# A four-layer token mixer: the first steps reordered, the output bias moved to VectorE, row sums with 128 equal columns

## The diff under test

Four things are done. (1) In the first steps, operations are put in another order: the sigmoids of step 1 go ahead of the rows of chunk 2 (step 0 and 1 have a `sig` buffer each), Pool's root for chunk 3 comes first in its step 1, VectorE places and normalizes chunk 2 after the convolution of step 0, the splits of the first output weights and of the attention weights go to steps 1 and 2, and `phi` is made at the end of the 16 steps. (2) `bout` is added on VectorE and no longer on Pool. (3) The row sums multiply by 128 equal columns of ones where they took one. (4) On TensorE, warming matmuls stand beside the first transposes, the second pair of sums comes in the middle of the output product, and the one-column products for the next layer's bias (`pe_beta`) stand together. Behind Pool's `pool_rs(2)` the making of `iavg` and `avg` also moves; the root of the slots' norm (`rz1`) goes behind the 16 steps. The diff, cut, in the order Pool, VectorE, TensorE:

```diff
+SUMW = 128
-        ones = sb("ones", [P, 2])
+        ones = sb("ones", [P, SUMW])
...
...
-            pool_rs(2)
...
-                if i:
+                if i >= 2:
                     pool_rs(i + 2)
...
-                xx = X[:, TPC * c:TPC * (c + 1), :]
-                pl.tensor_tensor(xx, xx, bout[:].unsqueeze(1).broadcast_to([P, TPC, D]), ALU.add).then_inc(s["bou"], 1)
+                if i == 0:
+                    low_conv(0)
+                    pool_rs(2)
...
+                elif i == 1:
+                    pool_rs(3)
+                    pl.wait_ge(s["pl_nb"], 4)
+                    low_gate(0)
+                    low_conv(1)
+                    low_gate(1)
...
+            norm_first(0)
             dv.memset(lim[0:MQ, :, 1:], EXP_M20).then_inc(s["pl_ac"], 1)
...
-            norm_first(0)
             norm_first(1)
+            dve_hlo(dv, 0)
             low_w(dv, "z", 0)
-            dve_hlo(dv, 0)
-            norm_first(2)
-            low_w(dv, "o", 0)
...
-                if i <= STEPS:
+                if i == 0 or i == STEPS:
                     dve_hlo(dv, i + 1)
                 if i == 0:
-                    dv.wait_ge(s["pl_f"], 6)
-                    dv.tensor_scalar(slots1[:], slots1[:], rz1[:, 1:2], RD, ALU.mult, ALU.mult).then_inc(s["dv_phi"], 1)
+                    norm_first(2)
+                if i == 1:
                     place(3)
                     dv.wait_ge(s["init_x"], NC)
-                    dv.wait_ge(s["ac_aw"], 1)
-                    dv.tensor_tensor(awlo[:], awst[:], awhi[:].bitcast(F32), ALU.subtract).then_inc(s["dv_aw"], 1)
...
+                    xx = X[:, TPC * kc:TPC * (kc + 1), :]
+                    dv.tensor_tensor(xx, xx, bout[:].unsqueeze(1).broadcast_to([P, TPC, D]), ALU.add).then_inc(s["bou"], 1)
                     dv.wait_ge(s["ac_y"], k + 1)
...
                 if i:
                     dve_ln(dv, i + 2)
+                if 0 < i < STEPS:
+                    dve_hlo(dv, i + 1)
...
+            pe.wait_ge(s["init_x"], 1)
+            warm(12)
             pe_tr(pe, 0)
+            warm(3)
...
                 if i == 0:
-                    pe.wait_ge(s["dv_phi"], 2)
-                    for h in range(H2):
-                        r = pe.transpose(MM[3][:, h * NS:(h + 1) * NS], slots1[:, h * P:(h + 1) * P], ident[:])
-                    r.then_inc(s["pe_ph"], 1)
+                    warm(8)
+                    pe_tr(pe, 1)
+                    warm(6)
...
-                                r = pe.matmul(MM[3][:, t:t + 1], hc[0:PH[h], k % 2, h, t * P:(t + 1) * P], ones[0:PH[h], 0:1],
+                                r = pe.matmul(MM[3][:, SUMW * t:SUMW * (t + 1)], hc[0:PH[h], k % 2, h, t * P:(t + 1) * P], ones[0:PH[h], :],
                                               start=(h == 0), stop=(h == 1))
...
                     for t in range(TPC):
+                        if t == 2:
+                            sums((2, 3)).then_inc(s["pe_y"], 1)
...
-                    sums((2, 3)).then_inc(s["pe_y"], 1)
```

More of the change, by code:

```diff
@@ L76, in blocks @@
         keep["hf_at"] = at[0]
-        hf = sb("hf", [P, H2, CH])
+        sig1 = sb("sig1", [P, H2, CH])
         hlo = sb("hlo", [P, 2, CH], F32R)
@@ L105, in blocks @@
         uclo = sb("uclo", [P, 2, CH], F32R)
-        sig = sb("sig", [P, H2, CH])
+        sig = sb("sig", [P, H2, CH]), sig1
         sghi = sb("sghi", [P, 3, H2, CH], F32R)
@@ L199, in _ @@
             sp.dma_start(wst["u"][:], A["wu"][0]).then_inc(s["dw_u"], 16)
-            sp.wait_ge(s["gat0"], 16 * TPC)
+            sp.wait_ge(s["gat1"], 16 * TPC)
             for k in "zo":
                 sp.dma_start(wst[k][:], A["w" + k][0]).then_inc(s["dw_" + k], 16)
-            sp.wait_ge(s["gat1"], 16 * TPC)
             sp.dma_start(bout[:], A["bout"][0]).then_inc(s["dw_b"], 16)
@@ L305, in low_gate @@
                 hi, lo = sghi[:, i % 3], sglo[:, i % 3]
-                pl.tensor_tensor(lo, sig[:, 0, :], hi[:, 0, :].bitcast(F32), ALU.subtract).then_inc(s["dv_sglo"], 1)
+                pl.tensor_tensor(lo, sig[p][:, 0, :], hi[:, 0, :].bitcast(F32), ALU.subtract).then_inc(s["dv_sglo"], 1)
                 pl.wait_ge(s["dv_sglo"], 2 * i + 1)
-                pl.tensor_tensor(hi[DB:P, 1, :], sig[0:DB, 1, :], hi[0:DB, 1, :].bitcast(F32), ALU.subtract).then_inc(s["dv_sglo"], 1)
+                pl.tensor_tensor(hi[DB:P, 1, :], sig[p][0:DB, 1, :], hi[0:DB, 1, :].bitcast(F32), ALU.subtract).then_inc(s["dv_sglo"], 1)
                 pl.wait_ge(s["dv_sglo"], 2 * i + 2)
@@ L325, in _ @@
             for i in range(STEPS):
-                c, l, p = i % NC, i // NC, i % 2
-                if i:
+                if i == 0:
+                    low_conv(0)
+                    pool_rs(2)
+                    pl.memset(iavg[:, 0:P], 0.0).then_inc(s["pl_f"], 1)
+                    pl.wait_ge(s["pl_f"], 1)
+                    pl.affine_select(out=iavg[:, 0:P], in_=iavg[:, 0:P], compare_op=ALU.not_equal, fill=1.0, base=0,
+                                     pattern=[[-1, P]], channel_multiplier=1).then_inc(s["pl_f"], 1)
+                    pl.wait_ge(s["pl_f"], 2)
+                    avg = iavg[:, P:]
+                    pl.memset(avg, 1.0 / MN).then_inc(s["pl_f"], 1)
+                    pl.wait_ge(s["pl_f"], 3)
+                    pl.affine_select(out=avg, in_=avg, compare_op=ALU.is_ge, fill=0.0, base=0,
+                                     pattern=[[-MN, NS // MN]], channel_multiplier=1).then_inc(s["pl_f"], 1)
+                    pl.wait_ge(s["pl_f"], 4)
+                    pl.affine_select(out=avg, in_=avg, compare_op=ALU.is_ge, fill=0.0, base=MN - 1,
+                                     pattern=[[MN, NS // MN]], channel_multiplier=-1).then_inc(s["pl_f"], 1)
+                elif i == 1:
[4 more added lines that the diff above has]
+                    low_gate(1)
+                else:
                     low_gate(i)
                     low_conv(i)
[L330 to L334, removed]
-                xx = X[:, TPC * c:TPC * (c + 1), :]
-                pl.tensor_tensor(xx, xx, bout[:].unsqueeze(1).broadcast_to([P, TPC, D]), ALU.add).then_inc(s["bou"], 1)
+            pl.wait_ge(s["dv_phi"], LAYERS)
+            pl.tensor_tensor(rz1[:, 1:2], rz1[:, 0:1], mhalf[:, 0:1], ALU.pow).then_inc(s["pl_f"], 1)
             def clamp(a):
@@ L503, in _ @@
         def _(ac):
+            ac.wait_ge(s["pads"], 3)
+            ac.activation(spare[:], ones[:, 0:1], ACT.Sigmoid)
             ac.wait_ge(s["ld_c"], 16)
@@ L506, in _ @@
             act_ln(ac, 0)
+            ac.wait_ge(s["dv_zero"], 11)
+            act_hi(ac, 0)
             act_w(ac, "z", 0)
[L508 to L514, removed]
             for i in range(STEPS + 2):
@@ L532, in _ @@
                                       ).then_inc(s["ac_tap"], 1)
-                    if i >= 1:
-                        ac.wait_ge(s["dv_sglo"], 2 * i)
-                    ac.activation(sig[0:DB, 1, :], MM[1][P - DB:P, :], ACT.Sigmoid, bias=pc[P - DB:P, l, 0, UB + 1:UB + 2]
+                    if i < 2:
+                        if i:
+                            ac.wait_ge(s["ac_sig"], 2)
+                            ac.copy(sghi[:, 0], sig[0][:]).then_inc(s["ac_sghi"], 1)
+                        else:
+                            act_ln(ac, 1)
+                    else:
+                        ac.wait_ge(s["dv_sglo"], 2 * (i - 1))
+                    ac.activation(sig[p][0:DB, 1, :], MM[1][P - DB:P, :], ACT.Sigmoid, bias=pc[P - DB:P, l, 0, UB + 1:UB + 2]
                                   ).then_inc(s["ac_sig"], 1)
                     ac.wait_ge(s["pe_v"], i + 1)
-                    ac.activation(sig[:, 0, :], MM[2][:], ACT.Sigmoid, bias=pc[:, l, 0, UB + 2:UB + 3]).then_inc(s["ac_sig"], 1)
+                    ac.activation(sig[p][:, 0, :], MM[2][:], ACT.Sigmoid, bias=pc[:, l, 0, UB + 2:UB + 3]).then_inc(s["ac_sig"], 1)
+                    if i == 1:
+                        act_ln(ac, 2)
                 if i <= STEPS:
                     act_hi(ac, i + 1)
-                if i < STEPS:
+                if 0 < i < STEPS:
                     ac.wait_ge(s["ac_sig"], 2 * (i + 1))
@@ L544, in _ @@
                         ac.wait_ge(s["pe_o"], 2 * (i - 2))
-                    ac.copy(sghi[:, i % 3], sig[:]).then_inc(s["ac_sghi"], 1)
+                    ac.copy(sghi[:, i % 3], sig[p][:]).then_inc(s["ac_sghi"], 1)
                 if i == STEPS + 1:
@@ L553, in _ @@
                         ac.wait_ge(s["dv_x"], TPC * k)
-                    ac.copy(y[:], MM[3][:, 0:TPC]).then_inc(s["ac_y"], 1)
+                    ac.copy(y[:], MM[3][:, 0:SUMW * TPC:SUMW]).then_inc(s["ac_y"], 1)
                 if i < STEPS:
@@ L559, in _ @@
                     ac.copy(uchi[:, p], uc[:, p]).then_inc(s["ac_uchi"], 1)
+                if c == 2 and l + 1 < LAYERS:
+                    act_w(ac, "u", l + 1)
+                if c == 3 and l + 1 < LAYERS:
+                    act_w(ac, "z", l + 1)
```

(115 more changed lines are left out.)

## What the kernel has to compute

```python
x = embedding[tokens] + pos_enc[:S][None]          # B, S, D = 8, 256, 192
for l in range(4):
    h = layernorm(x, ln_g[l], ln_b[l])
    u, v = split(h @ Win[l].T + b_in[l])
    uc = causal_depthwise_conv4(u, convw[l], convb[l])
    decay = exp(-softplus(uc @ Wd[l].T + bd[l]))
    Bm, Cm = uc @ WB[l].T + bB[l], uc @ WC[l].T + bC[l]
    state[t] = state[t-1] * decay[t] + (uc * Bm)[t]
    y = sum(state * Cm, axis=-1)                   # one number per token
    x = x + ((y * sigmoid(v)) @ Wout[l].T + bout[l])
x = x + attention(layernorm(x))
x = x + mixture(layernorm(x))                      # its slots: phi = l2norm(slots1) * D**0.5
```

## The kernel as it stood

| what | value |
|---|---|
| median of 3 runs | 705.6 us (702.92 to 707.56) |
| the profiled execution | 703.5 us, span 701.8 us |
| busy, TensorE / VectorE / ScalarE / Pool | 89% / 64% / 53% / 41% |
| mean granted clock of TensorE | 0.978 of 2.4 GHz |
| chain that ended last, by engine | PE 61%, DVE 16%, ACT 9%, issue 6%, POOL 5%, DMA 2% |

### Its profile

The page is one execution under the profiler, slowest core; times in us unless marked ns, Lnnn a source line. Parts: engine busy times, 40 slices in busy tenths (PEclk is TensorE's granted clock), DMA queues, the critical chain, the costliest instruction groups (busy, mean ns, idle before and its releaser), DMA issues.

```text
span 701.8 us, 11800 instructions
## 1 busy us (share of the span) xinstructions
PE 627.6 (89%) x4212; PEld 542.8 (77%) x4212; DVE 449.4 (64%) x1067; ACT 373.5 (53%) x944; POOL 287.5 (41%) x286
## 2 busy tenths in 40 slices
PE   1468999999999999898888887988999999999997
PEld 1357877877888788787877787657777899999997
DVE  6698999898899888565866654455666233333334
ACT  1766765866676666256647787454655322222220
POOL 5886677667656666345644221121000011111110
PEclk9979999999999999798999999999999999999999
DMA  6600010002000000000002000254100599999973
GB/s 128 174 0 2 1 63 11 1 2 64 9 2 7 1 0 1 1 1 0 1 1 58 12 1 1 68 136 189 59 2 0 133 306 317 307 309 325 327 245 108
DMA packets 24066, 59.23 MB, mean 84 GB/s; under 512 B 5496, under 2 KB 13040, under 8 KB 24008
## 3 DMA queue, kind: packets, MB, share of 16 engines
q1 hardware_dynamic: 19616, 53.70, 23.9%
q0 software_dynamic: 4128, 4.57, 3.5%
q10 hardware_dynamic: 264, 0.20, 0.1%
HBM read 53.70 MB, written 1.57 MB: 79 GB/s over the span
## 4 chain that ended last, share of the span: by engine, by line
PE 61%; DVE 16%; ACT 9%; issue 6%; POOL 5%; DMA 2%; SPq 0%; ACTq 0%; DVEq 0%; POOLq 0%
PE mm L184 14%; PE mm L1784 8%; PE op L1802 7%; PE op L184 6%; PE mm L1790 5%; PE mm L949 4%; DVE uc L799 4%; ACT xn L395 2%; PE tp L896 2%; PE op L1770 2%; PE op L1772 2%; DVE YN L1530 1%; DVE hs L843 1%; DVE sl2T L1605 1%; PE mm L1698 1%
## 5 line engine op out<-in xcount | busy, mean ns | idle before, releaser
L1396 POOL DMA_DIRECT2D oall<-osb x30 | 20.8, 693 | 181.8 <-DVE osb L1618 181.8
L1626 DVE SCALAR_TENSOR_TENSOR ac<-mm,b1b,gl 128x128 f32<-128x128 f32 x128 | 36.0, 344 | 91.3 <-ACT gl L1493 91.3
L1493 ACT ACTIVATE gl<-mm,b1b 128x128 f32<-128x128 f32 x128 | 36.6, 368 | 97.6 <-PE mm L1790 97.6
L799 DVE SCALAR_TENSOR_TENSOR uc<-u,pc,uc 128x512 f32<-128x512 f32 (+1 forms) x96 | 76.3, 809 | 18.8 <-ACT uc L530 16.6
L184 PE MATMUL mm<-uchi,whi_z 128*128 128x512 f32 (+1 forms) x160 | 66.7, 417 | 3.0 <-ACT dec L569 3.0
L395 ACT ACTIVATE xn<-X,nb,rs 128x192 f32<-128x192 f32 x80 | 37.3, 538 | 58.7 <-POOL nb L268 58.7
L184 PE MATMUL mm<-uchi,wlo_z 128*128 128x512 f32 (+1 forms) x160 | 64.1, 401 | 0.0
L1784 PE MATMUL mm<-sl2T,w1b 128*128 128x128 f32 x512 | 62.5, 275 | 0.0
L1784 PEld LDWEIGHTS mm<-sl2T,w1b 128*128 128x128 f32 x512 | 61.2, 192 | 0.2
L306 POOL TENSOR_TENSOR sglo<-sig,sghi 128x512 fp32r<-128x512 f32 x16 | 24.1, 1508 | 65.8 <-ACT sghi L545 65.7
L1802 PE MATMUL op<-w2b,ac 128*128 128x192 f32 x256 | 50.2, 339 | 0.2 <-DVE ac L1626 0.2
(11 more groups left out here) (287 smaller groups left out, 1705.3 us busy)
## 6 DMA issues: line engine op xcount, KB each, us to landing
w1b<-w SPq DMA_DIRECT2D x32, 768.0 KB, 8.4
w2b<-w SPq DMA_DIRECT2D x32, 384.0 KB, 4.6
wsl<-wsl SPq DMA_DIRECT2D x8, 576.0 KB
b2b<-b SPq DMA_DIRECT2D x32, 96.0 KB, 6.4
oall<-osb POOLq DMA_DIRECT2D x30, 96.0 KB, 7.2
wst_z<-wz SPq DMA_DIRECT2D x4, 576.0 KB, 4.9
wst_u<-wu SPq DMA_DIRECT2D x4, 384.0 KB, 3.7
out<-X SPq DMA_DIRECT2D x8, 192.0 KB, 2.3
```

Of the source, the lines that this page charges most:

```text
L799: dv.scalar_tensor_tensor(out=o, in0=u[r, p, h, :, k:k + S], scalar=pc[r, l, h, W1 + k - 1:W1 + k], in1=o, op0=ALU.mult, op1=ALU.add).then ...
L1493: ac.activation(gl[:, n % 2, c, :], MM[2 * (n % 2) + 1][:, c * P:(c + 1) * P], ACT.Gelu_apprx_tanh, bias=b1b[:, k, HID // P + c:HID // P + ...
L1626: dv.scalar_tensor_tensor(out=ac2[:, n % 2, c, :], in0=MM[2 * (n % 2)][:, c * P:(c + 1) * P], scalar=b1b[:, k, c:c + 1], in1=gl[:, n % 2, ...
```

## On the chip

The edit cost 0.54% of the run time.

The changed kernel takes 707.5 us (median of 20 runs, 706.0 to 714.89) against 704.65 us before in the same runs: ratio 1.0054, 95% interval 1.0032 to 1.0076. It is half a per cent slower, and lies above the forecast range of 684 to 705. The profiled execution took 706.85 us, span 705.1 us. The ratios leave out slow runs, those more than 1.5% above the fastest of their kernel: two of the four runs of the last experiment, the traced one among them, and one of ten in two others.

What follows compares the result with a forecast made beforehand. The prediction took TensorE to bound the token mixer's steps, and waits over VectorE the start. It summed 9 (start) + 3 + 1 (sums, clock) - 1 (bout) = 12 us off 705.6, so 693.6 us, range 684 to 705.

Steps and rivals of the forecast that it cites:

- the start: Before and in the first steps: 4 us off before the first convolution, 2 for slots and transposes, 3 for shorter second-step work.
- the row sums: On TensorE, 128 columns instead of one: no cost expected, at best 3 us gained; 1 us likeliest, with clock activity near 290 us.
- the price of the add: bout on VectorE: one more operation of 0.97 us per step, part returning through shorter taps; 1 us charged in all.
- The rival named in the prediction: VectorE bounds all 16 steps, no tap shortens, 15.5 us eat the start's gain: 712 us; slower by over 1% given 0.12.
- The bound of the steps: Token mixer's pipeline, about 60 to 285 us: TensorE bounds it, 47.8 of 50 us busy, VectorE close behind with 45.0.
- The 1 us hoped for from the clock near 290 us: Wide sums give somewhat more TensorE activity where its clock fell near 290 us: 1 us gained in the likeliest case.

Runs made afterwards that it cites:

- the last experiment: Only the add of bout moved from Pool to VectorE, right ahead of the row update, in the kernel before: four runs, ratio 1.0183 (1.0093 to 1.0274).

## Looking back

### Why the prediction was wrong

The forecast was 12 us less than before; measured were 2.9 us more (707.5 against 704.65). That the kernel came out slower and not faster has its main cause in the add of `bout` on VectorE. With that add alone put back on Pool, and everything else as changed, the kernel took 701.7 us, 0.5% less than before, instead of 0.5% more; the add is 5.8 us by the medians, 7 us by the two ratios (0.9950 and 1.0054, whose intervals do not meet). This price is shown beside sums with 128 columns: with one-column sums in the new order the kernel took 704.6 us with the add on VectorE and 702.6 us with it on Pool, and the intervals overlap widely (0.9945 to 1.0028, 0.9933 to 1.0015). In the new order it is the two together that cost.

The add is not the whole miss. Without its charge the forecast's other terms come to 13 us, and the kernel with the add back on Pool gained about 3. So the larger part of the miss lies in the start, forecast at 9 us, and in the sum itself, which counts those 9 us, then 3 and 1 us for the row sums, where the prediction gives the 3 as their best case and the 1 as their likeliest. With the likeliest alone it is 9 + 1 - 1 = 9 us, 696.6 us, still below what was measured.

**The step that failed and made the change a loss: the price of the add.** The prediction rightly foresaw that VectorE would rise from 45.0 to about 48 us in 50 (it is 48.56), "as full as TensorE", and then charged 1 us for it. Part was to come back through shorter convolution taps, the six products of a step, once Pool had less to do. They did get shorter: from a mean of 862 ns with the add on Pool to 845 ns with it on VectorE in the new order, and from 809 to 766 ns in the old. But in the new order the scans, VectorE's longest operation, went from 2623 to 2885 ns, 4.2 us more over 16 scans against 1.6 us won at 96 taps. The eleven steps from the fourth scan to the fifteenth took 181.8 us with the add on VectorE and 176.8 us with it on Pool: 0.46 us a step, half of the add's 0.94. Another place for the add did not help there: moved later in VectorE's turn, the kernel took 711.1 us. The rival named in the prediction, that VectorE becomes the bound of all steps and each pays 0.97 us, came nearest, with about half its price; that VectorE and not TensorE, busy 49.2 of 50 us, ends these steps is read from the trace, where VectorE's step has no gap.

**The bound of the steps was misread.** The prediction took TensorE, 96% busy, as what bounds the steps before. It was a near tie. A loop ran from the row update over statistics, Pool's root and `nb` (the negated mean times the root), the normalized rows, the eviction of `u`, the convolution's input, the taps and the rows' low parts back to the row update, and in most steps its `nb` did not end before the scan did. From 60 to 250 us TensorE waited 6.6 us and the taps 12.0 us on this loop. The add alone, put into that loop in the old order, made the kernel 1.8% slower (interval 0.9 to 2.7%, runs of 712.2 to 724.1 us), with VectorE still waiting before its taps in nearly every step. TensorE was as close: wide sums alone, in the old order, made it 1.15% slower.

**The start: right in mechanism, mis-sized.** The prediction took 9 us off for putting the first convolution ahead of the third chunk's placing and other work behind the first steps, "nearly all on the path"; the first scan came 11.2 us earlier (44.79 us against 56.03). But part of that was work put off and not work saved. With `bout` back on Pool the first three steps from scan to scan still took 55.1 us against 49.1, and 5.6 us of the head start were left at the fourth scan; the eleven steps after it took another 0.5 us, the last step, at the border to the attention, 1.5, and what follows 0.7, so that 2.9 us reached the end. In the changed kernel VectorE does the low parts of the attention weights (1.47 us) and of the output weights between the first scans, which stood ahead of them before. In the third step its six taps take 8.4 us instead of 4.5, while Pool makes up its delayed low parts of two sigmoids; before, it was the second step's taps, ahead of the first scan, that took 7.8. Likewise TensorE's clock, at full or half speed, was down after the first scan (0.68 from 46 to 50 us, 0.62 from 66 to 70), where before it was down mostly ahead of it (0.50 to 0.65 from 34 to 46 us, 0.63 from 54 to 58). How the 6 us divide among these was not tried.

**The sums: a price from another matmul.** The prediction divided busy time by count, found 122 ns for 128 columns in the mixture and 157 ns for one column in the sums, and expected no cost. In the mixture 128 columns do take 118 ns a record from start to start; in the sums they take 196 ns, and one column 143. Why the sums are dearer than the mixture was not tried. Four matmuls of the sums, eight records, so went from 1.14 to 1.57 us: 0.43 us twice a step. In the old order that cost 8 us of the total, in the new order with the add on VectorE some 3 us by the medians (704.6 and 707.5 us). With `bout` on Pool, wide and narrow sums measure alike (701.7 and 702.6 us, ratios to before of 0.9950 and 0.9974 with overlapping intervals), so that "no cost" held there, by luck and not for the reason given. TensorE no longer waits for the loop there and runs without a gap (50.0 of 50 us), in eleven steps of 16.07 us in the mean, as long as before (16.03). With one column the granted clock averaged 0.946 to 0.976 over ten runs, with 128 columns 0.978 to 0.980. Whether the clock is what evens out the two stays open: no run isolated it. The 1 us hoped for from the clock near 290 us is not shown: from 280 to 300 us the granted clock was 0.74 before, 0.77 after, and 0.66 with `bout` back on Pool.

### What to carry to other kernels

Moving an operation from an engine with slack to one that is 90% busy is free only if the slack is not spoken for. Add the operation to the engine's work in one step and compare with the step's length, not with the span; if the sum reaches the step, count on paying up to the whole operation (here 0.46 of 0.94 us). When several things bound a step nearly alike, the price of one edit depends on the others; time each part alone and each part left out before bundling. Price an operation from its own rows and not from another group's. An earlier first milestone is a gain only if the operations put off find idle time later, so forecast from a milestone several steps on.

### What the runs showed of the hardware

A Pool operation on four elements (`nb`) took 0.20 us or up to 2.15 us, by whether it met VectorE's scan; where it met it in the kernel before, the two ended within 0.02 us of each other. The Trainium skill (SBUF — State Buffer, "Who interferes with whom") says that a VectorE instruction with two inputs in SBUF contends with a GpSimd instruction that reads SBUF, since the second input comes through a read interface that both share, and calls the shared ports an exclusive lock; the trace agrees (1.90 us instead of 0.20). Taps show it on VectorE's side: six took 4.5 us with Pool idle and up to 8.4 us beside Pool's low parts. So a tiny operation on Pool's part of a chain can hold the chain up for nearly as long as VectorE's longest one.
